# Second cross-attention of a decoder: the low parts of the context and of the queries are made on GpSimd instead of VectorE

### What does this kernel compute?

```python
xn = layer_norm(x, g_x, b_x)
cn = layer_norm(context, g_c, b_c)
q = (xn @ Wq).reshape(B, N, H, DH).transpose(0, 2, 1, 3)
k = (cn @ Wk).reshape(B, M, H, DH).transpose(0, 2, 1, 3)
v = (cn @ Wv).reshape(B, M, H, DH).transpose(0, 2, 1, 3)
sim = jnp.einsum('bhid,bhjd->bhij', q, k) * jnp.float32(1.0 / np.sqrt(DH))
attn = jax.nn.softmax(sim, axis=-1)
out = jnp.einsum('bhij,bhjd->bhid', attn, v)
return out.transpose(0, 2, 1, 3).reshape(B, N, INNER) @ Wo
```

### Which lines change?

`c_low` (8 calls) and `q_low1` (8 calls) move from VectorE's program to GpSimd's, with the same shapes, and so do the two clears of the last column of `CXL`. On GpSimd `c_low(b + 1)` stands behind the split of step 3 (`LOW`) and `q_low1(b + 2)` behind that of step 8 (`CAST`); on VectorE `q_low1(b + 2)` stood in step 10 (`TURN2`).

```diff
--- before.py
+++ after.py
@@ -593,9 +593,29 @@
             pool.memset(CTL[2][CC:CA, :].bitcast(F32), 0.0).then_inc(on("k_ones"), 1)
             pool.wait_ge(on("k_ones"), 4)
 
-            for g in range(B * KT):
-                pool.wait_ge(on("p_made"), B * HALVES + g + 1)
-                pool.tensor_tensor(PL[g % 3][:, :, :], P1[g % 2][:, :, :], PH[g % 3][:, :, :].bitcast(F32), ALU.subtract).then_inc(on("p_split"), 1)
+            def q_low1(n):
+
+                pool.wait_ge(on("q_cast"), n + 1)
+                pool.tensor_tensor(QL[n % 3][:, :], QT[:, n, :], QH[n % 3][:, :].bitcast(F32), ALU.subtract).then_inc(on("q_split"), 1)
+
+            def c_low(b, k):
+                pool.wait_ge(on("c_high"), b + 1)
+                pool.tensor_tensor(CXL[k][:, :, 0:CC], CRAW[k], CXH[k][:, :, 0:CC].bitcast(F32), ALU.subtract).then_inc(on("c_split"), 1)
+
+            q_low1(0)
+            for t in CXL:
+                pool.memset(t[:, :, CC:CA].bitcast(F32), 0.0)
+            c_low(0, 0)
+            q_low1(1)
+            for b in range(B):
+                for kt in range(KT):
+                    g = b * KT + kt
+                    pool.wait_ge(on("p_made"), B * HALVES + g + 1)
+                    pool.tensor_tensor(PL[g % 3][:, :, :], P1[g % 2][:, :, :], PH[g % 3][:, :, :].bitcast(F32), ALU.subtract).then_inc(on("p_split"), 1)
+                    if kt == LOW and b + 1 < B:
+                        c_low(b + 1, (b + 1) % 2)
+                    if kt == CAST and b + 2 < B:
+                        q_low1(b + 2)
 
 
         @block.tensor
@@ -1568,11 +1588,6 @@
                     dve.wait_ge(on("qt_made"), h + 1)
                     dve.tensor_copy(QT[:, :, Q * h:Q * h + Q], bank(h % 4, N)[0:CA, :].rearrange("p (b q) -> p b q", b=B)).then_inc(on("qt_copied0"), 1)
 
-            def q_low1(n):
-
-                dve.wait_ge(on("q_cast"), n + 1)
-                tt(QL[n % 3][:, :], QT[:, n, :], QH[n % 3][:, :].bitcast(F32), ALU.subtract).then_inc(on("q_split"), 1)
-
             def turned_low(n, r, at):
 
                 dve.wait_ge(on("ct_high"), 2 * n + r + 1)
@@ -1614,10 +1629,6 @@
                 link(tt(SH1[:, 2, :], bias7[:, n, :], bank(1, 128)[0:NR, :], ALU.subtract))
                 link(dve.tensor_copy(SH1[:, 0, :].bitcast(F32R), SH1[:, 2, :]))
                 tt(SH1[:, 1, :].bitcast(F32R), SH1[:, 2, :], SH1[:, 0, :], ALU.subtract).then_inc(on("sh1_ready"), 1)
-
-            def c_low(b, k):
-                dve.wait_ge(on("c_high"), b + 1)
-                tt(CXL[k][:, :, 0:CC], CRAW[k], CXH[k][:, :, 0:CC].bitcast(F32), ALU.subtract).then_inc(on("c_split"), 1)
 
             def a_max(n, g, at=0):
 
@@ -1729,19 +1740,14 @@
                 tt(CRAW[k], CRAW[k], cst[:, 3, :].unsqueeze(2).to_broadcast([KP, KT, CC]), ALU.mult).then_inc(on("c_normal"), 1)
 
             def attend1():
-                q_low1(0)
                 dve.wait_ge(on("k_ones"), 3)
                 first_max(0)
                 key_sizes(0)
                 for r in range(1, NR):
                     first_max(r)
                 final_max(0)
-                for t in CXL:
-                    ts(t[:, :, CC:CA], ones[0:KP, 0:KT].unsqueeze(2), 0.0, None, ALU.mult)
                 shift(0)
-                c_low(0, 0)
                 turned_low(1, 0, 0)
-                q_low1(1)
                 turned_low(1, 1, 0)
                 row_max(1, 0)
                 for b in range(B):
@@ -1761,8 +1767,6 @@
                             c_squares(b + 2, b + 2)
                         if ahead and kt == SCALE:
                             c_scale(b + 2, b % 2)
-                        if b + 1 < B and kt == LOW:
-                            c_low(b + 1, (b + 1) % 2)
                         if b + 1 < B and kt == SIZES:
                             key_sizes(b + 1)
                         if kt in EARLY and b + 1 < B:
@@ -1773,7 +1777,6 @@
                             turned_low(b + 2, 0, 0)
                         if ahead and kt == TURN2:
                             turned_low(b + 2, 1, 0)
-                            q_low1(b + 2)
                         if kt in LATE and b + LATE[kt][0] < B:
                             row_max(b + LATE[kt][0], LATE[kt][1])
                         if b + 1 < B and kt == LATE_FINAL:
```

### Where does the old version spend its time?

How to read it: one execution, slowest core, us unless ns; L and a number is a source line. 1 busy time by engine, 2 the same in 40 slices (tenths; PEclk the granted TensorE clock), 3 DMA queues, 4 the chain that set the end, 5 groups by cost and what they waited for, 6 DMA issues and landing times.

```text
span 992.6 us, 9781 instructions
## 1 busy us (share of the span) xinstructions
PE 815.4 (82%) x3452; PEld 573.2 (58%) x3452; DVE 660.4 (67%) x886; ACT 515.2 (52%) x812; POOL 247.7 (25%) x149
## 2 busy tenths in 40 slices
PE   5567999999999987477766777898988989899862
PEld 3344655655656545356755435676776877678621
DVE  2837889988999635646557366686868768663036
ACT  1343666666655502265545425675766757567402
POOL 4250000000000200000000103565757556577500
PEclk9677999999999986599988576999989889999975
DMA  5426454545451133100000000010101010000000
GB/s 141 103 67 138 90 120 98 132 108 119 94 121 39 35 102 115 39 8 1 0 1 0 1 3 25 24 31 12 43 2 43 2 42 20 2 20 20 1 0 9
DMA packets 48189, 48.92 MB, mean 49 GB/s; under 512 B 32102, under 2 KB 41774, under 8 KB 48140
## 3 DMA queue, kind: packets, MB, share of 16 engines
q1 hardware_dynamic: 42876, 45.71, 19.1%
q10 hardware_dynamic: 5265, 2.60, 1.1%
HBM read 28.67 MB, written 0.50 MB: 29 GB/s over the span
## 4 chain that ended last, share of the span: by engine, by line
PE 56%; DVE 28%; ACT 7%; issue 4%; DMA 3%; POOL 1%; ACTq 0%; POOLq 0%; DVEq 0%; SPq 0%
PE ps L716 11%; PE ps L857 7%; PE ps L608 4%; DVE MXC L1599 4%; PE ps L800 4%; PE ps L680 3%; PE ps L702 3%; PE ps L841 3%; PE ps L842 3%; PE ps L843 3%; PE ps L1058 3%; DMA scratch<-SH 2%; DVE MX L1625 2%; PE ps L1094 1%; DVE PO L1892 1%
## 5 line engine op out<-in xcount | busy, mean ns | idle before, releaser
L598 POOL TENSOR_TENSOR PL<-P,PH 125x896 fp32r<-125x896 f32 x96 | 210.3, 2191 | 167.2 <-ACT PH L1315 166.9
L716 PE MATMUL ps<-prob_room,CX 125*97 125x448 f32 (+1 forms) x384 | 176.1, 541 | 0.0
L1199 ACT ACTIVATE prob_room<-ps,col_top 125x448 f32<-125x448 f32 x192 | 119.9, 633 | 47.7 <-PE ps L702 47.2
L1312 ACT ACTIVATE P<-ps,col_top 125x896 f32<-125x896 f32 x96 | 97.1, 1011 | 81.6 <-PE ps L843 78.8
L1667 DVE SCALAR_TENSOR_TENSOR prob_room<-prob_room 125x448 f32<-125x448 f32 x192 | 112.3, 618 | 23.5 <-ACT prob_room L1199 15.7
L1625 DVE TENSOR_REDUCE MX<-ps 112x1 f32<-112x1500 f32 x64 | 109.3, 1712 | 15.1 <-PE ps L680 14.6
L702 PE MATMUL ps<-QS,KS 98*125 98x224 f32 x384 | 117.1, 387 | 1.2 <-DMA QS<-scratch 1.2
L1599 DVE TENSOR_REDUCE MXC<-ps 128x2 f32<-128x1000 f32 (+1 forms) x77 | 88.4, 1148 | 41.8 <-PE ps L800 41.2
L702 PEld LDWEIGHTS ps<-QS,KS 98*125 98x125 f32 x384 | 71.2, 191 | 58.3 <-issue 47.2
L1315 ACT ACTIVATE PH<-ps,col_top 125x896 fp32r<-125x896 f32 x96 | 96.2, 1002 | 0.0
L680 PE MATMUL ps<-KS,QS 96*112 96x500 f32 x192 | 70.5, 477 | 5.7 <-DVE MX L1625 5.7
(11 more groups left out here) (362 smaller groups left out, 1464.8 us busy)
## 6 DMA issues: line engine op xcount, KB each, us to landing
KS<-KH SPq DMA_DIRECT2D x64, 187.5 KB, 3.8
RB<-scratch SPq DMA_DIRECT2D x14, 448.0 KB, 4.1
KS<-KL SPq DMA_DIRECT2D x32, 187.5 KB, 3.9
raw<-in_ctx_dram SPq DMA_DIRECT2D x8, 562.5 KB
CX<-in_ctx_dram SPq DMA_DIRECT2D x7, 562.5 KB
prob_room<-scratch SPq DMA_DIRECT2D x16, 224.0 KB, 3.1
wide_room<-in_L_attn_Whg_dram SPq DMA_DIRECT2D x4, 768.0 KB, 7.8
prob_room<-in_L_attn_Wo_dram SPq DMA_DIRECT2D x4, 384.0 KB, 9.4
```

Source lines behind the costliest of these rows:

```text
L598: pool.tensor_tensor(PL[g % 3][:, :, :], P1[g % 2][:, :, :], PH[g % 3][:, :, :].bitcast(F32), ALU.subtract).then_inc(on("p_split"), 1)
L716: mm(bank(6 + half, n)[0:CA, :], CX0[b % 4][:, kt, :], P[:, i % PB, 0:n], start=(kt == 0), stop=(kt == KT - 1)).then_inc(on("p_used"), 1)
L1199: fn(P[:, i % PB, 0:HALF], bank(3 + i % SB, HALF)[0:KP, :], ACT.Exp, bias=col_top[0:KP, 0:1]).then_inc(on("p_made"), 1)
L1312: fn(P1[g % 2][:, :, :], src, ACT.Exp, bias=col_top[0:KP, 0:1])
```

### What were the times without the change?

| | before |
|---|---|
| time, median of 3 runs | 992.29 us (991.57 to 993.68) |
| profiled execution | 994.36 us, span 992.6 us |
| TensorE matmul busy | 815.4 us (82%) |
| VectorE busy | 660.4 us (67%) |
| ScalarE busy | 515.2 us (52%) |
| GpSimd busy | 247.7 us (25%) |
| chain that ended last | PE 56%, DVE 28%, ACT 7%, issue 4%, DMA 3%, POOL 1% |
| L598, the splits of the probabilities on GpSimd | x96, 210.3 us, mean 2191 ns |
| mean granted TensorE clock | 0.883 of full speed |

### Faster or slower?

Change in run time: +1.0%.

The changed kernel takes 1002.36 us (median of 4 runs, 1000.84 to 1004.71); the kernel before, timed beside it, 991.93 us (4 runs, 988.01 to 993.68). The ratio is 1.0103, with a 95% interval of 1.0068 to 1.0138: slower by about 10 us. The profiled execution of the changed kernel took 1004.71 us, its span is 1002.6 us, 10.0 us longer than that of before.

A forecast was written before the change was run, and what follows sets the result against it. Probability tiles keep TensorE nearly filled, idle only where it needs a VectorE result. 992.3 - 4 (low context) + 12.6 (shift) + 1 (start) = 1002 us, taken as 1001 for some lucky turns; range 989 to 1010.

The forecast's parts named there:

- The main cause: Shift, steps 8 to 10: one VectorE operation more stands through one more GpSimd operation, about 2.1 us a batch, 12.6 us.
- The way to the other side: Shift: GpSimd gets its turn only when VectorE has finished, no 12.6 us, 989 us; faster by over 0.2% got 0.24.
- The low context: Steps 1 to 5: off VectorE it wins TensorE 0.5 to 0.8 us a batch, some 4 us; GpSimd's 2.7 us cost nothing.
- The low queries on VectorE in step 10: Step 10: taking them from VectorE gives nothing, as it waits afterwards.
- The start: Ahead of the first row maxima: the first low queries take 1 us longer.

### Why was the prediction right?

It forecast 1001 us, within 989 to 1010, and gave a slower kernel a chance of 0.66; 1002.36 us was measured, against 991.93 before. The main cause of the loss is that VectorE's chain of tiny operations that makes the shift of the exponent, for which TensorE stands still, now lasts through two GpSimd operations instead of one: 10.3 us over six batches. Point by point:

**The main cause, right, its size a little too large.** The prediction said that GpSimd's low queries, placed behind the split of step 8, would run back to back with the next split through the whole chain of the shift, and that VectorE, which takes turns with GpSimd, would stand through one more GpSimd operation in each of six batches, 12.6 us. Measured: from TensorE's flip of the maxima to the transposes that need the shift it takes 5.11 us instead of 3.33 in five batches and 4.45 instead of 3.06 in one, 10.3 us together. A batch costs 1.78 us and not 2.1: the low queries end where the one split had ended before, 2.9 us behind the flip, so that what is added is the split that follows, 2.02 us (727.52 to 729.54), and behind it only 0.14 us of the shift are left, where it had been 0.39 us (worked out from the ends in the timelines). That this is the cause is shown: with the same operations on the same engines, but the low queries made once the shift is over, the kernel takes 986.89 us, 1.5% less than the changed one, and the stretch is 3.33 us again in five batches; with the low queries alone moved it takes 1005.86 us, with the low context alone 987.61 us. The way to the other side, that GpSimd would get its turn only when the shift is finished, did not come: the low queries had their turn ahead of the end of the cast in all six batches.

**The low context, right.** Said: TensorE wins 0.5 to 0.8 us a batch, some 4 us, and GpSimd absorbs its 2.7 us before step 6. Measured: the step between two row products where VectorE had been late fell from 2.4 to 1.9 us in six batches, 3.0 us, and the steps before it gave 0.7 us, of which 0.3 with the low context alone moved; GpSimd needed 2.45 us. The kernel with this part alone was 0.41% (0.13 to 0.69%) faster.

**The low queries on VectorE in step 10, wrong.** Said: taking them away gives nothing, since VectorE waits afterwards. VectorE did wait afterwards, for TensorE's row product; but that product itself waits for the low queries, so that TensorE stood first and VectorE after it. The profile books TensorE's wait as "issue" and names no engine: 7.1 us in all with the low context alone moved, 1.9 us after the full change. Measured gain in the profile: 4.9 us over six batches. In the total time it was not seen: with the low queries moved but made after the shift the kernel takes 986.89 us, with them left on VectorE 987.61. The step that failed took idle time behind an operation for a sign that nobody waits for it.

**What was left out: TensorE's clock.** The granted clock from 600 to 900 us fell from 0.94 of full speed to 0.91, with the low queries alone moved it is 0.90, and with the low queries after the shift 0.94 again. TensorE stands 3.6 us instead of 1.8 ahead of the transposes in most batches, and behind that wait the eight transposes took 1.90 us in all six batches of the changed kernel, against 1.05 to 1.25 us in three of six before. The clock granted over these transposes is 0.50 of full speed in all six, the level of 1.2 GHz; before it is 1.00, 0.79 and 1.00 in those three and 0.50 in the others. The stretch from these transposes to the next took 3.4 us more in all. With the low queries made after the shift it is as long as before (30.2 us), with half of each on GpSimd it is 32.6, with all of them 33.7 and 34.2. So it comes with the wait and belongs to the main cause, which thus cost 10.3 + 3.4 us in the profile.

**The start, right in kind.** Said: the first low queries, ahead of the first row maxima, cost 1 us more. They take 2.08 us on GpSimd against 1.09 on VectorE. The first flip came 2.1 us later; the other 1.1 us lie before these queries, in code that the change doesn't touch; the six profiles of this case reach the first low queries at 578.6 to 581.9 us.

**The end.** From the last flip to the end the profile after has 2.9 us more, in code that is the same. In the four experiments' profiles this stretch takes 98.2 to 98.4 us as in the kernel before, the one with the low queries alone moved included. So it is a matter of that execution and no effect of the change; which of the other executions had it, no profile shows.

The main cause, 10.3 of a forecast 12.6 us, gives the time its direction and most of its size. That the sum came so close is largely luck. The effects of the change that the profile shows are 10.3 us for the shift, 3.4 for the clock and 1.0 at the start, less 4.9 for the low queries and 3.8 for the low context and the row products: 6.0 us, where the forecast had 9.6 before it was rounded and the medians differ by 10.4. The two errors in the forecast's terms, 2.3 us too much for the shift and 4.9 us of gain taken for nothing, were offset in part by the 3.4 us of clock that it left out, and the rest by time that lies in no stretch the change touches: in the profile 4.0 us of the start and the end, in the medians not shown where.

### What carries over to other kernels?

In this kernel an operation moved to GpSimd held TensorE up only where VectorE had short operations on SBUF that somebody waited for: the low context, 2.45 us, cost nothing, and the low queries, put ahead of a chain of tiny operations, added 1.78 us of about 2 to it in a batch, since back-to-back GpSimd operations left a turn at their seams only. So look for the serial chain first and order the moved operation behind it, by a wait on the chain's last result if need be. And where the profile books a wait as "issue" just behind an operation that feeds the waiting one, take the operation for the cause until a trace says otherwise.

### What did the runs show of the hardware?

- The engine that waits at a seam does not always get the turn. In five of six batches of the changed kernel the cast, begun 1.7 us ahead of GpSimd's end, ended 0.07 us behind the low queries, and the subtraction stood through the next split. With half the columns on GpSimd the cast stood, in all six batches, through the end of one GpSimd operation (769.24 in the batch of the cast of 768.46) and through all of the next, and ended at 771.34. Either way the shift was over soon after the second GpSimd operation: 0.14 us behind it in the first form, 0.39 in the second. What decides the turn stayed open.
- Operations of VectorE that read one operand from PSUM kept their time beside a running GpSimd operation: in the kernel before, the first subtraction of the shift at 679.39 took 0.27 us and in the changed kernel row maxima at 719.34 took 1.18 us, both beside a running split, while a cast of 7x128 from SBUF to SBUF, 0.21 us alone, took 1.80.
- GpSimd waits in the same way: before the change, a split begun at 743.93, while VectorE still centred the context, took 2.47 us instead of 2.12, and the low queries of the changed kernel took 3.01 us, against 2.09 with nothing in the way, when VectorE's multiply had the turn.
